# The first attention step's maxima taken from float32 q and k in four 32-row tiles, without the round trip through DRAM

## The diff under test

- The first step's maxima come from scores of float32 q and k. Two further weight matrices place the q and k of heads 0 to 3 at partitions 0, 32, 64 and 96, eight channels each, and one matmul per head takes one 32-row tile of TensorE, the four of a group going to different PSUM banks. ScalarE copies these q and k out in float32 (`read a`, `read b`). There are 40 such units (`FU`) in place of 39 score units, over seven PSUM banks in place of three; their diagonal units hold four query blocks of one head.
- q and k are still split in three parts, stored and loaded for the attention units, beside the first scores. For the first two pieces the residues are now taken by GpSimd from a float32 copy of ScalarE's, as for the others. The stores go in three groups of heads, each part written three times by a broadcast source, one group issued by ScalarE.
- The zero rows of the second and third operand buffers are copied by DMA from the first buffer's; GpSimd clears one buffer. VectorE clears v's operand.
- 20 bfloat16 matmuls run at the start on TensorE, on no data of the kernel (`WARM`).
- The preparation of v, suffix sums and statistics of the first two pieces moves partly behind the first attention units. `KEY_ORDER` and the constants of the steps' order have new values.

```diff
-KEY_ORDER = (2, 6, 4, 5, 0, 3, 7, 1)
+WARM = 20
+KEY_ORDER = (2, 0, 5, 6, 7, 4, 1, 3)
...
-PV_AT = ((9, 12, 17, 17, 24, 27, 30, 31, 36, 40, 40, 42), (10, 14, 16, 19, 24, 31, 32, 32, 38, 38, 41, 41))
-SU_AT = (1, 1, 2, 3, 4, 5, 6, 7, 7, 8, 9, 11, 12, 13, 13, 14, 15, 16, 17, 18, 20, 21, 22, 23, 24, 25, 26, 27, 29, 29, 30, 32, 33, 34, 34, 35, 37, 37, 38)
+PV_AT = ((8, 12, 17, 19, 21, 21, 30, 33, 36, 42, 42, 42), (7, 10, 17, 17, 24, 24, 30, 30, 34, 41, 41, 43))
+SU_AT = (1, 1, 2, 3, 4, 5, 6, 7, 7, 8, 10, 11, 12, 13, 13, 14, 15, 16, 18, 18, 19, 21, 22, 23, 25, 26, 26, 27, 29, 29, 30, 32, 32, 33, 34, 35, 35, 38, 38)
...
+def first_units():
+    units = []
+    for half in (1, 0):
+        low = 4 * half
+        groups = [((low + 1, low, 1), (low + 3, low, 3)), ((low + 2, low, 2),)]
+        if half:
+            groups += [((i, 0, 4),) for i in (7, 6)]
+        groups.append(tuple((i, i, 1) for i in range(low, low + 4)))
+        if half:
+            groups += [((i, 0, 4),) for i in (5, 4)]
+        units += [(half, h, blocks) for blocks in groups for h in range(G)]
+    return units
+FIRST_BANKS = ((0, 1, 2, 3), (4, 0, 1, 2), (3, 4, 5, 6), (0, 1, 2, 3), (4, 5, 6, 0), (1, 2, 3, 4), (5, 6, 0, 1),
+               (2, 0, 1, 6), (2, 0, 1, 6), (2, 0, 1, 6))
+def first_bank(n):
+    return FIRST_BANKS[n // G][n % G]
+FU = first_units()
+NFU = len(FU)
+FU_DIAG = [n for n, u in enumerate(FU) if u[2][0][0] == u[2][0][1]]
+NFR = NFU - len(FU_DIAG)
+FHALF1 = sum(u[0] for u in FU)
+FHALF1_R = FHALF1 - 4
+FKEYS0 = min(n for n, u in enumerate(FU) if u[2][0][1] < 4)
...
-MASK_DELAY = 1
+MASK_DELAY = 0
...
-PREPARE = {'norm': 1, 'fill xt': 4, 'read xt': 4, 'scan': 12, 'fill q': 12, 'read q': 12, 'mid q': 13, 'low q': 18, 'fill k': 15, 'read k': 17, 'mid k': 18, 'low k': 25, 'split': 28, 'scale': 32, 'fill v': 40, 'read v': 40, 'fill suf': 51, 'read suf': 56}
-FFN = {'halve': 6, 'near': 26, 'far': 31, 'fill ffn': 60, 'read ffn': 60, 'tanh': 61, 'gate': 63}
-FINISH = {'divide': 33, 'times': 49, 'fill ot': 65, 'read ot': 65, 'fill y': 68, 'read y': 68, 'add': 68, 'store': 73}
-AT = ({'max 0': 2, 'fill out 0': 7, 'read out 0': 7, 'fill rows 0': 10, 'read rows 0': 11, 'v': 25, 'fill rows 1': 31, 'read rows 1': 31, 'fill out 1': 34, 'read out 1': 37, 'weight 0': 16, 'weight 1': 38, 'parts 0': 0, 'parts 1': 27, 'load 1': 0, 'load 0': 35}, {'max 0': 2, 'fill out 0': 5, 'read out 0': 5, 'fill rows 0': 7, 'read rows 0': 7, 'v': 16, 'fill rows 1': 31, 'read rows 1': 31, 'fill out 1': 33, 'read out 1': 34, 'weight 0': 3, 'weight 1': 31, 'parts 0': 0, 'parts 1': 27, 'load 1': 4, 'load 0': 22})
...
+PREPARE = {'norm': 1, 'fill xt': 5, 'read xt': 4, 'scan': 12, 'fill q': 12, 'read q': 12, 'mid q': 13, 'low q': 24, 'fill k': 15, 'read k': 18, 'mid k': 25, 'low k': 25, 'split': 28, 'scale': 28, 'fill v': 41, 'read v': 40, 'fill suf': 54, 'read suf': 55}
+FFN = {'halve': 9, 'near': 31, 'far': 39, 'fill ffn': 59, 'read ffn': 60, 'tanh': 62, 'gate': 62}
+FINISH = {'divide': 46, 'times': 45, 'fill ot': 65, 'read ot': 65, 'fill y': 67, 'read y': 67, 'add': 67, 'store': 71}
+AT = ({'max 0': 2, 'fill out 0': 7, 'read out 0': 7, 'fill rows 0': 10, 'read rows 0': 10, 'v': 22, 'fill rows 1': 32, 'read rows 1': 31, 'fill out 1': 27, 'read out 1': 32, 'weight 0': 9, 'weight 1': 35, 'parts 0': 0, 'parts 1': 26, 'load 1': 2, 'load 0': 31}, {'max 0': 4, 'fill out 0': 6, 'read out 0': 6, 'fill rows 0': 8, 'read rows 0': 7, 'v': 23, 'fill rows 1': 32, 'read rows 1': 32, 'fill out 1': 30, 'read out 1': 33, 'weight 0': 5, 'weight 1': 34, 'parts 0': 0, 'parts 1': 27, 'load 1': 0, 'load 0': 15})
...
+            if u == 0 and par == 0 and what == "AU":
+                yield from rest(NFU + of[0])
...
-FIRST = [('SETUP', 'measure', 0), ('SETUP', 'statistics', 0), ('PREPARE', 'norm', 0), ('SETUP', 'measure', 1), ('PREPARE', 'fill xt', 0), ('SETUP', 'statistics', 1), ('PREPARE', 'norm', 1), ('SETUP', 'counts', 0), ('PREPARE', 'read xt', 0), ('PREPARE', 'read q', 0), ('PREPARE', 'fill q', 0), ('PREPARE', 'mid q', 0), ('PREPARE', 'mid k', 0), ('PREPARE', 'fill k', 0), ('PREPARE', 'read k', 0), ('PREPARE', 'read xt', 1), ('PREPARE', 'fill xt', 1), ('PREPARE', 'third q', 0), ('PREPARE', 'third k', 0), ('PREPARE', 'low q', 0), ('PREPARE', 'mid q', 1), ('PREPARE', 'low k', 0), ('PREPARE', 'fill q', 1), ('SETUP', 'first operands', 0), ('PREPARE', 'fill k', 1), ('PREPARE', 'read q', 1), ('PREPARE', 'read k', 1), ('PREPARE', 'third q', 1), ('PREPARE', 'third k', 1), ('PREPARE', 'mid k', 1), ('PREPARE', 'low q', 1), ('PREPARE', 'low k', 1), ('SETUP', 'first operands', 1), ('SETUP', 'weights', 0)]
-BETWEEN = {('measure', 2): -1, ('statistics', 2): -1, ('scan', 0): 0, ('fill v', 0): 2, ('read v', 0): 2, ('scale', 0): 1, ('fill suf', 0): 4, ('read suf', 0): 4, ('fill v', 1): 10, ('read v', 1): 10, ('scan', 1): 12, ('scale', 1): 16, ('fill suf', 1): 14, ('read suf', 1): 13}
-ONCE = ("measure", "statistics")
+FIRST = [('SETUP', 'measure', 0), ('SETUP', 'statistics', 0), ('PREPARE', 'norm', 0), ('SETUP', 'measure', 1), ('PREPARE', 'read xt', 0), ('PREPARE', 'fill xt', 0), ('SETUP', 'statistics', 1), ('PREPARE', 'read a', 0), ('PREPARE', 'fill a', 0), ('PREPARE', 'read b', 0), ('PREPARE', 'fill b', 0), ('PREPARE', 'norm', 1), ('SETUP', 'v zero', 0)]
+BETWEEN = {('mid q', 1): 7, ('statistics', 2): 37, ('first', 0): 10, ('first', 1): 10, ('read q', 0): -1, ('fill v', 0): 39, ('read suf', 1): 53, ('counts', 0): 36, ('fill v', 1): 41, ('scan', 1): 49, ('fill rows', 1): 32, ('mask', 3): 33, ('diag', 1): 27, ('read q', 1): 7, ('others', 0): 27, ('load', 0): 14, ('read xt', 1): 1, ('low k', 0): 7, ('fill a', 1): 4, ('third q', 1): 18, ('mid k', 0): 3, ('read v', 0): 41, ('read a', 1): 4, ('spread', 0): 13, ('mid q', 0): -1, ('max', 1): 28, ('mask', 1): 27, ('scan', 0): 37, ('others', 1): 42, ('low q', 1): 25, ('read b', 1): 5, ('fill suf', 0): 47, ('v', 0): 45, ('weights', 0): 25, ('fill b', 1): 4, ('third k', 0): 11, ('fill q', 1): 7, ('second', 1): 23, ('fill k', 1): 11, ('scale', 0): 20, ('read v', 1): 41, ('load', 3): 39, ('low q', 0): 6, ('fill k', 0): 3, ('fill suf', 1): 54, ('parts', 1): 29, ('mask', 0): 12, ('scale', 1): 48, ('diag', 3): 38, ('load', 1): 22, ('measure', 2): 31, ('diag', 0): 26, ('mid k', 1): 9, ('weight', 1): 26, ('read suf', 0): 47, ('diag', 2): 37, ('third q', 0): 3, ('low k', 1): 25, ('fill xt', 1): 3, ('read rows', 1): 32, ('second', 0): 20, ('load', 2): 25, ('mask', 2): 29, ('third k', 1): 19, ('fill q', 0): -1, ('read k', 1): 11, ('read k', 0): -1}
+ONCE = ("measure", "statistics", "weights", "counts", "first", "second", "others", "spread", "load", "mask", "diag")
+AHEAD_OF = {"max": ("MAX", 1), "weight": ("WEIGHT", 1), "parts": ("PARTS", 1), "fill rows": ("FILL", "rows", 1),
...
+    for n in range(NFU):
+        yield "FIRST", 0, 0, [n]
+        yield from rest(n)
...
+        def floats(p, side):
+            return (y1, y2, z, th)[2 * p + side][:, :, :].rearrange("p n d -> p (n d)")
+        def first_scores_bank(n):
+            bank = first_bank(n)
+            if bank == SBANKS + STBANKS:
+                return pv_ps[:, :]
+            return s_ps[:, bank, :] if bank < SBANKS else st_ps[:, bank - SBANKS, :]
...
+        def first_operands(engine, stage, p, done):
+            first, end = {"first": (0, 1), "second": (1, 2), "others": (2, NG)}[stage]
+            tok, lanes, heads = P * piece_block(p), slice(HE * G * first, HE * G * end), slice(G * first, G * end)
+            for c, ready in enumerate(("qk_hi", "qk_mid", "qk_low")):
+                for side in range(2):
+                    engine.wait_ge(S[ready], 2 * p + side + 1)
+                    rows = split_dram[0, heads, :, c, :, bass.ds(tok, PT)] if side == 0 else \
+                        split_dram[1, heads, :, :, c, bass.ds(tok, PT)]
+                    part = parts(p)[lanes, side, c, :].rearrange("l (n t) -> l n t", n=1)
+                    engine.dma_start(rows.rearrange("h f n t -> (h f) n t"),
+                                     part.to_broadcast([lanes.stop - lanes.start, NP3, PT])).then_inc(S[done], 16)
+        def load_rows(engine, half, t):
+            engine.wait_ge(S["rows_copied"], 2 * t + (1 if half else 2))
+            engine.dma_start(q_op[MROW:MROW + NP3, t % OPS, :, half * PT:(half + 1) * PT], top_t[:, half, :])\
+                .then_inc(S["rows_loaded"], 16)
...
+            sp.wait_ge(S["zeros_set"], 2)
+            for op in (q_op, k_op):
+                for n in range(1, OPS):
+                    sp.dma_start(op[64:P, n, :, :], q_op[64:P, 0, :, :]).then_inc(S["zeros_spread"], 16)
...
+            def spread_rows():
+                sp.wait_ge(S["rows_set"], 1)
+                sp.wait_ge(S["zeros_spread"], 16 * 2 * (OPS - 1))
+                for n in range(1, OPS):
+                    sp.dma_start(k_op[MROW:MROW + NP3, n, :, :], k_op[MROW:MROW + NP3, 0, :, :])\
+                        .then_inc(S["rows_spread"], 16)
...
+                if t == 0:
```

(209 more changed lines are left out.)

102 lines of the change are left out of this document (51 added, 51 removed).

## What the kernel has to compute

```python
# x: (4, 1024, 128); 16 heads of 8 channels; all float32
xn = layernorm(x)
xh = xn.reshape(4, 1024, 16, 8).transpose(0, 2, 1, 3)
q, k, v = split(einsum('bhce,ef->bhcf', xh, Wqkv) + bqkv, 3)
att = einsum('bhqe,bhke->bhqk', q, k) / sqrt(8)
att = softmax(att * tril(ones, k=-1), axis=-1)      # masked scores are 0, not -inf
s = einsum('bhqk,bhke->bhqe', att, v).transpose(0, 2, 1, 3).reshape(4, 1024, 128) @ Wr + br
f = einsum('bsi,oi->bso', fp8_round(clip(xn / input_scale)) * input_scale, weight_fp8 * weight_scale) + bias
out = x + s * silu(f)
```

## The kernel as it stood

| | |
|---|---|
| median of 3 runs | 566.7 us (565.84 to 567.51) |
| profiled execution, own time | 565.91 us |
| its span | 564.2 us |
| TensorE busy | 508.7 us (90%) |
| VectorE busy | 462.8 us (82%) |
| ScalarE busy | 445.3 us (79%) |
| GpSimd busy | 331.4 us (59%) |
| mean granted TensorE clock | 0.975 of full speed |

### Its profile

One profiled execution on the slowest core, in us unless ns is written; L12 is line 12 of the kernel. 1 busy time (PEld: TensorE's weight loads), 2 busy tenths in 40 slices (PEclk: granted clock), 3 DMA queues, 4 the chain that ended last, 5 costly groups with the idle time before them and its releaser, 6 DMA issues.

```text
span 564.2 us, 12618 instructions
## 1 busy us (share of the span) xinstructions
PE 508.7 (90%) x3951; PEld 240.3 (43%) x4006; DVE 462.8 (82%) x847; ACT 445.3 (79%) x935; POOL 331.4 (59%) x688
## 2 busy tenths in 40 slices
PE   2377999979999999999999999999999999999984
PEld 1153435343444435453445435453445444543342
DVE  5788998987887998879887998879887999799423
ACT  1443988887978889888888889889888888888971
POOL 4372595455944586477755586478756556464650
PEclk9895999997999999999999999999999999999999
DMA  5485054010620153120720153110710104000000
GB/s 186 117 259 152 22 172 116 10 44 3 221 75 3 44 168 87 44 63 5 228 65 21 44 169 86 44 63 11 234 56 22 44 19 111 2 22 1 3 20 37
DMA packets 41298, 43.67 MB, mean 77 GB/s; under 512 B 2064, under 2 KB 39440, under 8 KB 41232
## 3 DMA queue, kind: packets, MB, share of 16 engines
q1 hardware_dynamic: 40944, 42.34, 24.8%
q10 hardware_dynamic: 288, 0.53, 0.3%
HBM read 21.50 MB, written 20.97 MB: 75 GB/s over the span
## 4 chain that ended last, share of the span: by engine, by line
PE 62%; DVE 17%; issue 8%; ACT 7%; POOL 5%; DMA 1%; ACTq 0%; DVEq 0%; another core or an unknown queue 0%; POOLq 0%
PE pv_ps L841 19%; PE s_ps L805 16%; PE st_ps L819 16%; DVE tops L1031 7%; PE mix_ps L733 5%; ACT probs L681 4%; DVE tops L1040 3%; PE mix_ps L747 1%; POOL diag L1152 1%; DVE xn L936 1%; PE mix_ps L778 1%; DVE scaled L1064 1%; POOL probs L1194 1%; PE mix_ps L784 1%; ACT sums_t L689 1%
## 5 line engine op out<-in xcount | busy, mean ns | idle before, releaser
L681 ACT ACTIVATE probs<-st_ps 128x512 f32<-128x512 f32 (+2 forms) x624 | 320.8, 577 | 55.9 <-PE st_ps L819 37.7
L1031 DVE TENSOR_REDUCE tops<-s_ps 128x1 f32<-128x512 f32 (+4 forms) x496 | 292.2, 631 | 47.0 <-PE s_ps L805 45.1
L805 PE MATMUL s_ps<-k_op,q_op 96*128 96x128 bf16 (+3 forms) x1152 | 218.5, 279 | 22.5 <-DVE tops L1031 10.0
L819 PE MATMUL st_ps<-q_op,k_op 128*128 128x512 bf16 (+3 forms) x713 | 201.9, 326 | 3.8 <-issue 1.5
L1194 POOL TENSOR_SCALAR_AFFINE_SELECT probs<-probs 128x128 f32<-128x128 f32 (+2 forms) x368 | 130.6, 369 | 126.4 <-ACT probs L681 116.7
L841 PE MATMUL pv_ps<-probs,v_op 128*32 128x512 f32 (+3 forms) x1536 | 156.4, 499 | 0.4 <-ACT probs L681 0.4
L805 PEld LDWEIGHTS s_ps<-k_op,q_op 96*128 96x128 bf16 x1152 | 93.9, 99 | 83.7 <-DVE tops L1031 25.9
L819 PEld LDWEIGHTS st_ps<-q_op,k_op 128*128 128x128 bf16 x768 | 67.8, 98 | 123.6 <-ACT probs L681 82.9
L1040 DVE TENSOR_REDUCE tops<-diag 128x8 f32<-128x1024 f32 x64 | 77.6, 1213 | 12.9 <-POOL diag L1152 12.8
L652 ACT ACTIVATE diag<-s_ps 128x512 f32<-128x512 f32 x128 | 79.4, 620 | 9.4 <-PE s_ps L805 9.4
L1152 POOL TENSOR_SCALAR_AFFINE_SELECT diag<-diag 128x1024 f32<-128x1024 f32 x64 | 70.3, 1099 | 5.5 <-ACT diag L652 5.1
(11 more groups left out here) (111 smaller groups left out, 410.1 us busy)
## 6 DMA issues: line engine op xcount, KB each, us to landing
split_dram<-qk_p SPq DMA_DIRECT2D x36, 384.0 KB, 3.4
q_op<-split_dram SPq DMA_DIRECT2D x32, 288.0 KB
k_op<-split_dram SPq DMA_DIRECT2D x32, 288.0 KB
out<-y SPq DMA_DIRECT2D x8, 256.0 KB, 2.0
split_dram<-qk_p SPq DMA_DIRECT2D x6, 288.0 KB, 4.0
split_dram<-probs SPq DMA_DIRECT2D x6, 288.0 KB, 3.9
x_all<-x SPq DMA_DIRECT2D x3, 512.0 KB, 6.9
split_dram<-qk_p SPq DMA_DIRECT2D x6, 96.0 KB, 2.1
```

The lines of the kernel that those rows point to most:

```text
L681: act.activation(probs[:, buffer(n, t, RING, NAU), 0:w], st_ps[:, buffer(n, t, STBANKS, NAU), 0:w], ACT.Exp, scale=SCALE)\
L805: mm = pe.matmul(s_ps[:, buffer(n, t, SBANKS, NSU), c * w:(c + 1) * w], q_op[0:MROW, t % OPS, h, P * i:P * (i + 1)], k_op[0:MROW, t % OPS, ...
L819: mm = pe.matmul(st_ps[:, buffer(n, t, STBANKS, NAU), c * nq:(c + 1) * nq], k_op[:, t % OPS, h, P * kb:P * (kb + 1)], q_op[:, t % OPS, h, ...
L1031: dve.tensor_reduce(tops[:, half, i % 4, heads[0]:heads[-1] + 1, slot], s_ps[:, buffer(n, t, SBANKS, NSU), 0:len(heads) * nk * P].rearrang ...
```

## Measured

Change in run time: -1.5%.

The changed kernel takes 557.8 us (median, 556.66 to 559.83) against 566.9 us before: a ratio of 0.9845, 95% interval 0.981 to 0.988. That is 9.1 us less.

What follows compares the result with a forecast made beforehand. A chain ending in VectorE's reductions was taken to bound the startup, then TensorE, busy about 31 of every 32 us. A start some 14 us earlier, less about 5 us returned, gains 9 to 10 us: 557 us, range 549 to 565.

Steps and rivals of the forecast that it cites:

- an earlier start of attention, 14 us, less 5 us of work pushed behind it: Startup and the steps after: attention starts some 14 us earlier, about 5 us return, 9 to 10 us are gained.
- The first reductions begin near 15.5 us, the maxima stand at 33 to 35 us: Startup: quicker q and k products let VectorE's first reduction begin near 15.5 us, with upper-half maxima at 33 to 35 us.
- the sum had 17.7: Startup, VectorE's score reductions: sixteen of 0.68 us, narrower ones 4.4 us, two diagonals at 1.21 us, together about 17.7 us.
- Four float32 tiles run at once, and VectorE stays the limit: First scores: four float32 tiles at once, priced by the value products at 9.8 us a step, leave VectorE the limit.
- The first product follows the maxima by 6.4 us, near 41 us: Start of attention: the same 6.4 us as before lie behind the maxima; operands from DRAM land at about that time.
- About 5 us of a lead of 14 return, to work pushed beside attention: Early attention: statistics, scans and the first batch's v and suffix pieces now lie beside attention, returning about 5 us.
- The order of the steps as a mere risk: All attention steps: the new order appears only in the rival, costing TensorE 1 us in each step.
- its rival: Whole kernel: tiles run serially, zero copies and split delay operands, order costs 1 us a step: 570 us; slower 0.09.
- The chance given for faster, 0.85: Whole kernel: chance 0.85 that the change is faster, beside 0.06 for the same and 0.09 for slower.

## Afterwards

### Why the time was forecast and the reason was not

The prediction said 557 us, and 557.8 us was measured. Its reason was an earlier start of attention, 14 us, less 5 us of work pushed behind it. The time came out for another reason: **the new order of the steps makes the gain.** The order is a set of constants that place score units, value products and the other stages among the attention units. With these constants alone in the kernel before, the time as a ratio to that kernel's is 0.9852 (0.9829 to 0.9875); with the new front alone it is 0.9995 (0.9978 to 1.0013); with both it is 0.9845 (0.981 to 0.988). Two wrong terms of nearly equal size, about 9 us of front that isn't there and about 8 us of order that was left out, cancelled. That the time was met is luck.

- **The first reductions begin near 15.5 us, the maxima stand at 33 to 35 us.** Right: 14.54 and 34.88 us. The stretch between was 20.3 us where the sum had 17.7: VectorE paused once for 2.6 us, until q and k of the second piece were there, and the start 1 us earlier made up for a part of it. The warm-up's part is about 1 us: without it the maxima stand at 36.30 us and the last copy of the rows comes 1.0 us later.
- **Four float32 tiles run at once, and VectorE stays the limit.** Right for the upper half. The changed kernel's timeline, a product of all 128 rows and then one unit of four heads:

```profile
19.05 1.02 PE L884 MATMUL mix_ps<-y,w_early 128*128 128x512 f32 x2
...
20.00 0.70 PE L964 MATMUL st_ps<-th,y 32*128 32x512 f32 x3
20.02 0.69 PE L964 MATMUL pv_ps<-th,y 32*128 32x512 f32 x1
...
20.53 0.60 PE L964 MATMUL st_ps<-th,y 32*128 32x512 f32 x3
20.55 0.59 PE L964 MATMUL pv_ps<-th,y 32*128 32x512 f32 x1
```

A float32 matmul shows as two records here. The four heads' products start within 0.02 us of each other and end 1.14 us after the first began, where one product of 128 rows took 1.02 us. The Trainium skill, "TensorE: Matmul & The Clock Gate", section "Why this matters for your kernels", says that small-K matmuls on slices of 32 partitions run concurrently, and gives 3.07 times for four tiles of 512 columns. The trace agrees that the four overlap; four times 1.02 us over 1.14 us makes 3.6 times here. In the lower half's scores TensorE had little idle time left: it was busy 4.71 of 5 us from 35 to 40 us, at a granted clock of 0.50, and VectorE 5.00.
- **The first product follows the maxima by 6.4 us, near 41 us.** Wrong: 12.6 us, at 47.44 us. The rows of the negated maxima were copied only at 39.99 us, 5.1 us after the maxima where it had been 3.0. Two engines were late at once. TensorE had the lower half's first scores to do ahead of the rows' product, at a granted clock of 0.50, and reached that product at 38.61 us; ScalarE was issuing twelve stores from 30.0 to 37.7 us and had other work behind them:

```profile
35.02 2.65 PE L964 MATMUL s_ps<-th,z 32*128 32x256 f32 x6 [0.43 <-DVE tops L1203]
...
37.72 0.40 ACT L835 ACTIVATE wf_dq<-w_late 128x128 f32<-128x128 f32 x1 [6.99 <-issue]
...
38.57 1.28 ACT L781 ACT_TABLE_LOAD   x1
38.61 0.59 PE L915 MATMUL mix_ps<-identb,top_p 128*12 128x128 bf16 x4 [0.27 <-ACT wf_t L837]
...
39.99 0.57 ACT L788 ACTIVATE top_t<-mix_ps 12x512 bf16<-12x512 f32 x1
40.64 1.41 ACTq L573 DMA_DIRECT2D q_op<-top_t  x1
```

From the issue of the rows' DMA to the first product it then took 6.8 us, where it had been 2.75, with the DMA engines at a share of 1.00 from 40 to 45 us and 0.97 from 45 to 50 us. With those stores issued by SyncE the rows' product still ran at 38.60 us and the copy at 39.23 us, so the hold of ScalarE was 0.8 us of the delay. The first product then came at 44.7 us, 2.7 us earlier: the other 1.9 us lie behind the copy, where the transfers are. How much the crowded transfers cost by themselves stays open.
- **About 5 us of a lead of 14 return, to work pushed beside attention.** This is the step that failed most. The lead was 8.3 us at the first product. ScalarE copies the rows of the negated maxima twice in each step, and at the third copy, about one step later, 0.5 us of the lead was left. From the first product to the third copy of the rows the kernel with the front alone needs 35.3 us where the kernel before needs 26.0. The same two windows, before and then with the front alone:

```profile
55.69:81.67 25.98, 25.15 (x169) 10.67 (x171) 24.64 (x48) 22.97 (x46) 18.23 (x35) 0.95 0.33 104
```

```profile
47.04:82.33 35.29, 30.72 (x192) 14.91 (x195) 26.40 (x48) 25.97 (x52) 18.94 (x36) 0.85 0.48 141
```

Of the 9.3 us, 5.6 are more work of TensorE (30.72 less 25.15), 3.7 more idle time (4.57 less 0.83). The work is the v product of the second piece and the suffix products of the first two, 4.3 us, and the same matmuls at a lower clock (0.85 of full speed for 0.95). In the kernel before, those products ran between 31 and 41 us, ahead of the maxima, where TensorE had idle time (busy 7.37 of 12 us from 32 to 44 us, VectorE 11.00). The idle time is chiefly a wait for ScalarE's copy of v (1.5 us) and one for VectorE's reductions (2.4 us), which stood behind a scan that itself waited 2.9 us for a suffix product that had been moved two units behind it. With that product four units earlier the changed kernel took a ratio of 0.9796 in place of 0.9845, about 2.8 us less, and its trace leads by 2.6 us from there to the end. So this part of the lead was not lost to a steady limit but to the place that the move gave one product.
- **The order of the steps as a mere risk.** The prediction priced it only as a cost of 1 us in each step, in its rival, and gave it no term in its own sum. It was in fact worth 6.3 us between the third and the last copy in the traces (442.3 us in place of 448.6), and 8 us by the ratios of the times. The places of scores, value products and masks alone give about 3 us of it (ratio 0.9947, 0.9918 to 0.9975). In a window of four steps of equal work TensorE idles 3.1 us where it idled 3.9 (the order alone and before) and its busy time is 0.7 us shorter; which of the constants does that was not taken apart further. Early in the run a larger piece lies: the kernel before has a stretch in which TensorE's clock falls, which the changed kernel doesn't have.

```profile
124.00:130.00 6.00, 3.39 (x15) 0.71 (x15) 5.39 (x10) 5.02 (x9) 1.95 (x5) 0.71 0.00 0
130.00:136.00 6.00, 6.00 (x30) 2.41 (x30) 3.10 (x5) 3.74 (x8) 1.50 (x3) 0.72 0.01 3
```

TensorE is busy 3.39 of 6 us in the first of these, with one wait of 2.4 us for VectorE's reductions, and is granted 0.71 and 0.72 of full speed as the mean of these windows; in the changed kernel both stand at 1.00, with 5.01 and 5.87 us busy. The order isn't alone in avoiding this: with the order alone the windows stand at 0.84 and 0.87, and with the front alone at 1.00 and 1.00, though TensorE was busy only 2.94 us in the first. The four traces, from the fourth copy of the rows to the eighth (steps 2 and 3, 482 matmul records in each) and from there to the last:

| kernel | fourth to eighth copy, us | TensorE busy, us | granted clock | eighth to last copy, us |
|---|---|---|---|---|
| before | 67.5 | 63.1 | 0.95 | 368.7 |
| front alone | 64.8 | 60.3 | 1.00 | 369.8 |
| order alone | 65.0 | 61.1 | 0.97 | 364.6 |
| both (changed) | 63.6 | 59.7 | 1.00 | 364.7 |

So in these traces the 4.0 us of the last column are the order's alone, and either half of the change gives 2.5 to 2.7 us in steps 2 and 3, both together 4.0. The front alone returns its part elsewhere: 1.1 us in the last column, and 1.4 us behind the last copy, where its granted clock is 0.88 in place of 0.99. These are single executions; why the clock falls in one kernel and not in the other stays open.

The chance given for faster, 0.85, was borne out; the mechanism behind it was not. A time that is met isn't a reason that is met; the kernels with one half of the change each could tell.

### What to carry to other kernels

When a change moves both a startup and the constants of a tuned order, run each half alone: an event that occurs once in every step, followed through both traces, shows first in which stretch the difference grows. Work that ran in TensorE's idle time during a startup is paid for once it stands beside a loop in which TensorE is the limit (4.3 us here), and in an in-order queue its place can cost more than its length: a suffix product of 1.16 us, two units behind the scan that waits for it, took 2.6 us. Small DMA issues just ahead of the point that releases the first step are better kept off the engine that the release must pass through: moving twelve of them brought the first product 2.7 us earlier here, though nothing at the end.

### What was not expected of the hardware

- Twelve DMA issues of 96 KB each held ScalarE for 7.7 us, a median of 0.59 us each, while DMA share was 0.8 and more. With SyncE issuing them, a copy of 0.57 us that had stood behind them on ScalarE came only 0.8 us earlier, since it then waited for TensorE.
- Moving the statistics behind the first exponential cost ScalarE two more table loads, 1.28 us each, at 43.26 us and 45.75 us of the changed kernel's timeline; the next function started 0.01 us after the load before it had ended:

```profile
43.26 1.28 ACT L685 ACT_TABLE_LOAD   x1
44.55 0.21 ACT L685 ACTIVATE std<-vareps 128x8 f32<-128x8 f32 x1
...
45.75 1.28 ACT L798 ACT_TABLE_LOAD   x1
```

- TensorE's granted clock fell to 0.50, the lower of its two levels (1.2 of 2.4 GHz), in the window from 30 to 35 us (mean 0.76), in which it was busy 2.53 of 5 us. It stayed there from 35 to 50 us, though it was busy 4.71 and 4.07 of 5 us in the first two of these three windows. Without the warm-up matmuls at the start the same four windows read 0.83, 0.50, 0.50 and 0.50, so they did nothing against this fall. The changed kernel by windows:

```profile
30.00:35.00 5.00, 2.53 (x14) 1.20 (x14) 4.40 (x9) 0.72 (x1) 1.00 (x1) 0.76 0.80 183
35.00:40.00 5.00, 4.71 (x19) 3.17 (x20) 5.00 (x20) 2.22 (x5) 1.10 (x5) 0.50 0.87 252
40.00:45.00 5.00, 4.07 (x37) 3.55 (x35) 1.41 (x12) 3.38 (x7) 1.09 (x1) 0.50 1.00 275
45.00:50.00 5.00, 1.32 (x4) 0.83 (x6) 3.56 (x4) 3.59 (x6) 1.15 (x1) 0.50 0.97 294
```
